# The image loop of a vision-tower kernel announces its closing branch on every engine

## The chip, the cores and the metric

One core of one Trainium2 chip runs the kernel. The metric is the device time of one execution in microseconds; lower is better. Three executions of the kernel before are on record, and one more with the profiler.

## The reference

64 images of 3 x 224 x 224 go through one layer of a tower: patch embedding into 196 tokens of 256, a gated delta-rule attention with 16 value heads, and a feed-forward part with a router. In the reference's own words, shortened:

```python
h = patches @ W_embed + b_embed + pos_embed                      # (64, 196, 256)
# attention on _layernorm(h):
mixed = silu(causal_conv(h @ W_qkv, conv_w)); z = h @ W_z
beta = sigmoid(h @ W_b); g = -exp(A_log) * softplus(h @ W_a + dt_bias)
def step(S, xs):                                                 # over the 196 tokens
    q_t, k_t, v_t, g_t, b_t = xs
    S = S * exp(g_t)[..., None, None]
    kv = einsum('bhk,bhkv->bhv', k_t, S)
    S = S + einsum('bhk,bhv->bhkv', k_t, (v_t - kv) * b_t[..., None])
    return S, einsum('bhk,bhkv->bhv', q_t, S)
o = o * rsqrt(mean(o * o) + EPS) * norm_w * silu(z)
h = h + o @ W_out
# feed-forward on _layernorm(h):
h = h + square(relu(x @ Ws1)) @ Ws2 + routed_experts(x)          # routed part weighted by trunc(prob)
```

All values are float32.

## The kernel before

Each image's 196 tokens are two chunks of 98. The 16 value heads are worked on in four groups of four heads, called pairs p = 0 to 3 in the code (NP = 4). The delta rule is solved per chunk by inverting a triangular matrix of 98 x 98: GpSimd inverts its 14 x 14 diagonal blocks (`invert`, L1071 and L1076), after a trip through DRAM that lays them out by lane (SyncE's `to_lanes` and `from_lanes`), and TensorE joins blocks in two levels (`level_y`, `level_x`). TensorE's head-wise matmuls all go through the helper `four`, whose one line is L525.

Every engine has its own program, written out by hand. It is a prologue, then slots, then an epilogue; `images` (L264 and after) lays the slots out. A slot (b, p) does the last part of pair p of image b and, between, the front part of the pair three slots ahead, inverses for those two and one slots ahead, and the output of the slot before. The order inside a slot is a written list on each engine, and the engines meet at semaphores, whose awaited values depend on b.

Image 0's four slots are written out. The four slots of images 1 to 62 are the body of a loop, `with eng.Fori(1, NI - 1) as b` at L273, one loop on each of TensorE, VectorE, ScalarE and GpSimd. Image 63's four slots are written out again. SyncE has its own such loop at L384, over images 1 to 61. A loop has a first part (its register of the image number), the body, and a closing compare-and-branch that jumps back to the body's start while images are left. No barrier stands at the closing branch: each engine takes it when it gets there.

What stands at the two sides of that branch:

- TensorE: `output` of (b, 3), chunk 1 (8 matmuls of L525), then the branch, then `solve_1` of (b + 1, 0) (8 matmuls of L525), `project` (L454, 8 matmuls), `embed` of the image after (L421, 24 matmuls), `solve_2` (L525), `turn_v` (L495), and `level_y` (L525), which reads the blocks xn that a transfer brings.
- VectorE: `coupled` (L1331) and `silu` (L1270), the branch, then `mean_squares` (L1382, L1384), `convolve` (L1261), `embedding` (L1155) with its statistics, and `read_y` (L1338).
- ScalarE: `spread_b2` (L873), the branch, then `square_o` (L911), `read_u1` (L889), `evacuate` (L820).
- GpSimd: `norms` (L1054, L1056), the branch, then `head_norm` (L1082).

ScalarE's `turn_inverse` (L880) copies the inverted blocks, and SyncE's `from_lanes` (L310, L316) sends them out and brings them back.

Of the kernel before, what the change touches and what calls it, by code (L numbers as in the profile page):

```python
# [109 lines left out]
def build(nc, t, NI):  # L110
    with ExitStack() as ctx:
# [153 lines left out]
        def images(eng, prologue, slot, epilogue):  # L265

            prologue()
            for p in range(NP):  # L270
                slot(0, p, False, NI > 1)
            if NI > 2:
                with eng.Fori(1, NI - 1) as b:  # L273
                    for p in range(NP):
                        slot(b, p, True, True)
            if NI > 1:
                for p in range(NP):
                    slot(NI - 1, p, True, False)
            epilogue()
# [13 lines left out]
        def _(sp):  # L293
# [64 lines left out]
            def slot(b, p, tail, more):  # L358
                a, i = ahead(b, p, more, 3), ahead(b, p, more, 2)
                if p == 0 and tail:  # L360
                    bring_h(b - 1)
                if p == 0 and more == 2:
                    sp.wait_ge(sem["embedded"], value(b + 1, "embedded"))
                    load_x(b + 2)
                if p == 0 and more:
                    keep_h(b + 1)
                if i:
                    from_lanes(*i)
                if a:
                    to_lanes(*a)  # L370
                if p == 1 and tail:
                    store(b - 1)
# [8 lines left out]
                for p in range(NP):  # L381
                    slot(0, p, False, (NI > 1) + (NI > 2))
            if NI > 3:
                with sp.Fori(1, NI - 2) as b:  # L384
                    for p in range(NP):
                        slot(b, p, True, 2)
            for b in range(max(1, NI - 2), NI):
# [22 lines left out]
        def _(pe):  # L410
# [356 lines left out]
            def epilogue():  # L767
# [7 lines left out]
                expert_out(b)  # L775

            images(pe, prologue, slot, epilogue)


# [29 lines left out]
        def _(act):  # L809
# [205 lines left out]
            def epilogue():  # L1015
# [4 lines left out]
                gap_exp(b)  # L1020

            images(act, prologue, slot, epilogue)

            act.wait_ge(sem["count_ready"], 1)
# [14 lines left out]
        def _(pool):  # L1039
# [79 lines left out]
            def epilogue():  # L1119
                head_norm(NI - 1, NP - 1)  # L1120
                scale_gate(NI - 1, NP - 1)
                layer_root(NI - 1, "2")

            images(pool, prologue, slot, epilogue)

            pool.wait_ge(sem["count_ready"], 1)
# [474 lines left out]
```

## Time and profile before

| | |
|---|---|
| median of 3 executions | 7185.1 us (7180.72 to 7193.26) |
| the profiled execution, its own time | 7246.18 us |
| its span, first to last instruction | 7244.3 us |
| mean granted clock of TensorE | 0.97 |
| busy: TensorE, VectorE, ScalarE, GpSimd | 95%, 75%, 48%, 40% |
| bytes moved by transfers | 378.42 MB, 52 GB/s on average |

The profile was taken of one execution, which took 61 us longer than the median. Engines are PE (TensorE's matmuls), PEld (its weight loads), DVE (VectorE), ACT (ScalarE), POOL (GpSimd) and SP (SyncE). Register, branch and semaphore instructions do not count as busy and have no rows of their own; time in which an engine waits for nothing that the profile shows is called issue.

### The profile page before, as it was taken

The page shows a single profiled execution, that of the slowest core. Times are in us where ns is not written, and L with a number is a line of the kernel's source. Part 1 is how long each engine was busy: PE and PEld are TensorE (multiplying, and loading weights), DVE is VectorE, ACT ScalarE, POOL GpSimd, SP SyncE. Part 2 cuts the span into 40 slices and gives each one's busy share as a digit, 9 for nine tenths or more (in the row PEclk, how much of TensorE's full clock was granted, in tenths as well). Part 3 has the DMA queues.
Part 4 walks back from the last instruction along what each step waited for, and adds up shares of the span by engine and source line. Part 5 has one row for each costly group of instructions (what it writes and reads, how often), then busy time and mean ns, then how long its engine had stood idle before and what let it go on. Part 6 is the DMA issues. An engine that isn't in the chain of part 4 may idle for free.

```text
span 7244.3 us, 182898 instructions
## 1 busy us (share of the span) xinstructions
PE 6865.3 (95%) x58114; PEld 6015.0 (83%) x58114; DVE 5442.9 (75%) x16029; ACT 3506.4 (48%) x10370; POOL 2910.1 (40%) x8196
## 2 busy tenths in 40 slices
PE   4999999999999999999999999999999999999998
PEld 3888888888888888888888888888888888888887
DVE  3877777777777777777777777777777777777775
ACT  2544544545445445455454454454554544444543
POOL 1444443434444344444344443444343444444442
PEclk7999999999999999999999999999999999999998
DMA  2222222222222222222222222222222222222221
GB/s 63 50 51 57 52 50 55 50 55 49 55 51 52 51 57 52 50 58 48 55 52 52 50 52 50 58 52 50 56 49 56 52 52 51 52 50 58 52 47 37
DMA packets 1278518, 378.42 MB, mean 52 GB/s; under 512 B 1236794, under 2 KB 1250004, under 8 KB 1277238
## 3 DMA queue, kind: packets, MB, share of 16 engines
q1 hardware_dynamic: 1277622, 366.40, 24.5%
q8 instruction: 572, 9.37, 0.6%
q14 instruction: 324, 2.65, 0.1%
HBM read 225.96 MB, written 140.31 MB: 51 GB/s over the span
## 4 chain that ended last, share of the span: by engine, by line
PE 86%; DMA 8%; issue 3%; DVE 1%; ACT 1%; SPq 1%; POOL 0%; ACTq 0%; DVEq 0%; POOLq 0%
PE bank L525 38%; PE bank L454 10%; PE bank L620 6%; PE bank L421 5%; PE bank L465 5%; DMA xt<-inverses 4%; DMA inverses<-inv 4%; PE bank L507 4%; PE bank L477 3%; PE bank L554 2%; PE bank L517 2%; PE bank L612 2%; PE bank L495 1%; PE bank L596 1%; PE bank L586 1%
## 5 line engine op out<-in xcount | busy, mean ns | idle before, releaser
L1338 DVE TENSOR_TENSOR y<-bank,mask 98x392 f32<-98x392 f32 x1024 | 575.7, 562 | 844.2 <-PE bank L525 842.7
L1082 POOL TENSOR_TENSOR oss<-oss,eps_head 98x8 f32<-98x8 f32 x256 | 51.3, 200 | 2673.0 <-DVE oss L1384 2673.0
L1261 DVE SCALAR_TENSOR_TENSOR yc<-bank,conv_w,yc 128x193 f32<-128x193 f32 (+2 forms) x3072 | 1054.0, 412 | 69.3 <-ACT yc L820 51.2
L525 PE MATMUL bank<-xn,mp 128*98 128x98 f32 x8192 | 932.4, 257 | 65.4 <-DMA xt<-inverses 64.2
L525 PEld LDWEIGHTS bank<-u,mp 56*98 56x98 f32 (+1 forms) x8192 | 788.2, 165 | 182.8 <-issue 124.4
L525 PE MATMUL bank<-u,mp 56*98 56x64 f32 (+1 forms) x8192 | 908.3, 253 | 4.4 <-ACT u L889 2.0
L1071 POOL TENSOR_TENSOR inv_tmp<-lanes,inv 56x12 f32<-56x12 f32 (+5 forms) x3072 | 792.4, 258 | 240.7
L525 PEld LDWEIGHTS bank<-xn,mp 128*98 128x98 f32 x8192 | 802.4, 168 | 101.2 <-DMA xt<-inverses 80.9
L454 PE MATMUL bank<-hT,w_qkv 128*128 128x196 f32 x4096 | 882.7, 364 | 0.0
L1076 POOL TENSOR_TENSOR inv<-inv,inv_tmp 56x12 f32<-56x12 f32 (+5 forms) x3072 | 775.6, 252 | 241.3 <-POOL inv_tmp L1071 0.2
L454 PEld LDWEIGHTS bank<-hT,w_qkv 128*128 128x128 f32 x4096 | 748.7, 210 | 0.0
L820 ACT ACTIVATE yc<-bank,conv_w 128x196 f32<-128x196 f32 x1024 | 379.7, 422 | 673.4 <-PE bank L454 664.5
L894 ACT ACTIVATE w_<-bank,small_c 98x256 f32<-98x256 f32 x512 | 244.0, 476 | 908.6 <-PE bank L525 902.8
L873 ACT ACTIVATE bm<-mask,b 98x98 f32<-98x98 f32 x2048 | 603.3, 367 | 121.9 <-DVE b L1297 121.8
L525 PE MATMUL bank<-rv,xt 128*98 128x64 f32 x4096 | 447.8, 254 | 176.8 <-issue 174.5
L829 ACT ACTIVATE gs<-mask,g 98x98 f32<-98x98 f32 x2048 | 601.6, 372 | 4.0 <-DVE g L1208 4.0
L525 PEld LDWEIGHTS bank<-rv,xt 128*98 128x98 f32 x4096 | 414.2, 172 | 191.9 <-issue 183.5
L1331 DVE TENSOR_TENSOR mp<-bank,eb 98x392 f32<-98x392 f32 x1024 | 531.5, 561 | 46.9
L525 PEld LDWEIGHTS bank<-w_,xt 128*98 128x98 f32 x4096 | 431.8, 173 | 64.2 <-issue 62.6
L620 PE MATMUL bank<-w_out,ogT 128*98 128x256 f32 x2048 | 455.4, 381 | 0.7 <-DVE ogT L1392 0.7
L525 PE MATMUL bank<-y,xt 128*98 128x98 f32 x4096 | 445.4, 251 | 3.5 <-DVE y L1338 3.4
L525 PE MATMUL bank<-xt,y 128*98 128x98 f32 x4096 | 446.7, 252 | 1.3 <-DVE y L1338 1.3
(160 smaller groups left out, 13919.9 us busy)
## 6 DMA issues: line engine op xcount, KB each, us to landing
blocks<-mp SPq DMA_DIRECT2D x512, 150.1 KB
xn<-inverses SPq DMA_DIRECT2D x256, 300.1 KB
xt<-inverses SPq DMA_DIRECT2D x256, 300.1 KB
xT<-in_x SPq DMA_DIRECT2D x64, 588.0 KB, 4.2
inverses<-inv SPq DMA_DIRECT2D x512, 42.9 KB
h_kept<-h_new SPq DMA_DIRECT2D x64, 196.0 KB
h<-h_kept SPq DMA_DIRECT2D x64, 196.0 KB
out<-out_t SPq DMA_DIRECT2D x64, 196.0 KB
```

Source lines behind the costliest of these rows:

```text
L421: mm = pe.matmul(bank[7][0:C, c * D:(c + 1) * D], xT[:, k, c * C:(c + 1) * C], w_embed[:, k, :], start=(k == 0), stop=(k == KP - 1))
L454: mm = pe.matmul(bank[4 + half][:, r * T:(r + 1) * T], w_qkv[:, k, tile * 128:(tile + 1) * 128], hT[:, k, :], start=(k == 0), stop=(k == K ...
L525: mm = pe.matmul(into[0:C, h_ * w:(h_ + 1) * w], lhsT(h_), rhs(h_), start=True, stop=True)
L620: mm = pe.matmul(bank[7][0:C, c * D:(c + 1) * D], ogT[:, q // 2, q % 2, c * C:(c + 1) * C], w_out[:, q, :], start=(q == 0), stop=(q == VT ...
L820: nc.scalar.activation(yc[:, 2 * half + r, :], src[:, r, :], ACT.Copy, scale=conv_w[:, tile, TAPS - 1:TAPS]).then_inc(sem["tap_ready"], 1)
L829: nc.scalar.activation(gs[:, c, h_, :], upto, ACT.Copy, scale=g[:, c, QH * p + h_:QH * p + h_ + 1]).then_inc(sem["g_spread"], 1)
L873: nc.scalar.activation(bm[:, c, h_, :], upto, ACT.Copy, scale=b2[:, c, h_:h_ + 1]).then_inc(sem["b2_spread"], 1)
L1071: nc.gpsimd.tensor_tensor(taken, over(low[:, j + 1:, j], j, 2), over(x[:, j, 0:j], n, 1), ALU.mult).then_inc(sem["inv_step"], 1)
L1076: nc.gpsimd.tensor_tensor(x[:, j + 1:, 0:j], x[:, j + 1:, 0:j], taken, ALU.subtract).then_inc(sem["inv_step"], 1)
L1261: V.scalar_tensor_tensor(yc[:, tile, late:], bank[4 + half][:, r * T:(r + 1) * T - late], w, yc[:, tile, late:], ALU.mult, ALU.add).then_i ...
L1331: V.tensor_tensor(mp[:, p, c, hs], over(bank[5 + kk][0:C, 2 * C * c:2 * C * (c + 1)].rearrange("p (r n) -> p r n", r=2), 2, 1), over(eb[:, ...
L1338: V.tensor_tensor(y[:, c], quad(bank[2 + c], C), over(mask[:, LEVEL + lv, :], QH, 1), ALU.mult).then_inc(sem["y_ready"], 1)
```

## The change

The two loops over the images are made by the same helper with one option more. With the option, each engine that runs the loop gets one more instruction, the first of every iteration, which names the loop's closing branch and says that it is likely taken, and so where the code goes on. Nothing else differs: the bodies, their order, the semaphores and their values, and the tail of each program are the same.

```diff
@@ -270,7 +270,7 @@
             for p in range(NP):
                 slot(0, p, False, NI > 1)
             if NI > 2:
-                with eng.Fori(1, NI - 1) as b:
+                with nc.Fori(1, NI - 1, engines=(eng.engine,), hint_back_edge=True) as b:
                     for p in range(NP):
                         slot(b, p, True, True)
             if NI > 1:
@@ -381,7 +381,7 @@
                 for p in range(NP):
                     slot(0, p, False, (NI > 1) + (NI > 2))
             if NI > 3:
-                with sp.Fori(1, NI - 2) as b:
+                with nc.Fori(1, NI - 2, engines=(sp.engine,), hint_back_edge=True) as b:
                     for p in range(NP):
                         slot(b, p, True, 2)
             for b in range(max(1, NI - 2), NI):
```

The loops over the images that stand in the branch for routed experts, at each program's end, are left as they are.

## Rows read from the trace of the kernel before

**Rows 1.** The page, busy time of each engine, share of the span, instructions.
```profile
PE 6865.3 (95%) x58114; PEld 6015.0 (83%) x58114; DVE 5442.9 (75%) x16029; ACT 3506.4 (48%) x10370; POOL 2910.1 (40%) x8196
```

**Rows 2.** Waits: engine, line, waited for: us in total, times, longest us.
```profile
PE bank L525 <- issue: 174.5, 61, 3.3
DVE oss L1382 <- issue: 193.9, 61, 3.9
...
PE bank L525 <- DMA xt<-inverses: 64.2, 67, 3.3
```

**Rows 3.** Chain in order of time, images 1 to 2: start us, us, what.
```profile
368.15 0.83 PE bank L525 x8
368.99 2.87 issue
371.85 0.90 PE bank L525 x8
372.75 2.18 PE bank L454 x8
374.93 6.07 PE bank L421 x24
```

**Rows 4.** The same chain, images 2 to 3.
```profile
479.23 2.81 issue
482.04 1.26 PE bank L525 x8
483.30 2.69 PE bank L454 x8
485.99 5.18 PE bank L421 x24
```

**Rows 5.** The same chain, the last time round.
```profile
7012.49 2.96 issue
...
7019.40 5.18 PE bank L421 x24
```

**Rows 6.** Stretches: us, busy of PE, PEld, DVE, ACT, POOL, PEclk, DMA share, GB/s.
```profile
366.00:372.00 6.00, 3.13 (x28) 2.16 (x26) 5.41 (x18) 3.55 (x11) 0.00 (x0) 1.00 0.38 74
372.00:378.00 6.00, 6.00 (x27) 5.08 (x28) 2.33 (x7) 1.13 (x3) 1.80 (x2) 0.72 0.43 97
262.00:268.00 6.00, 6.00 (x44) 5.18 (x45) 5.29 (x13) 3.65 (x12) 0.20 (x1) 1.00 0.50 123
458.00:462.00 4.00, 2.57 (x27) 2.21 (x25) 3.89 (x11) 1.35 (x4) 2.04 (x3) 1.00 0.83 174
```

**Rows 7.** The chain where the loop is entered, images 0 to 1.
```profile
262.76 1.53 PE bank L525 x16
264.29 1.38 PE bank L454 x8
265.67 5.18 PE bank L421 x24
```

**Rows 8.** The page, queues that bring instructions: packets, MB, share of engines' span.
```profile
q8 instruction: 572, 9.37, 0.6%
q14 instruction: 324, 2.65, 0.1%
```

**Rows 9.** VectorE in order of time: start, us, what [idle before <-releaser].
```profile
266.82 0.68 DVE L1382 TENSOR_REDUCE oss<-osq 98x8 f32<-98x512 f32 x1
270.98 0.69 DVE L1155 TENSOR_TENSOR h_new<-bank,pos_b 98x512 f32<-98x512 f32 x1 [1.27 <-PE bank L421]
375.16 0.69 DVE L1382 TENSOR_REDUCE oss<-osq 98x8 f32<-98x512 f32 x1 [3.03 <-issue]
381.12 0.69 DVE L1155 TENSOR_TENSOR h_new<-bank,pos_b 98x512 f32<-98x512 f32 x1 [2.29 <-PE bank L421]
```

**Rows 10.** ScalarE and GpSimd after their branch, images 1 to 2.
```profile
372.79 0.39 ACT L889 ACTIVATE u<-bank 98x256 f32<-98x256 f32 x1 [2.03 <-PE bank L525]
376.12 0.20 POOL L1082 TENSOR_TENSOR oss<-oss,eps_head 98x8 f32<-98x8 f32 x1 [11.04 <-DVE oss L1384]
```

**Rows 11.** TensorE where the loop falls through, images 62 to 63.
```profile
7124.43 0.86 PE L525 MATMUL bank<-rv,xt 128*98 128x64 f32 x8
7129.08 0.93 PE L525 MATMUL bank<-xn,mp 128*98 128x98 f32 x8 [0.59 <-DMA xt<-inverses]
```

## The prediction, made before the changed kernel was run

> **What bounds the kernel now.** I read the page first. TensorE is busy for 6865 of 7244 us [rows 1], so it is the engine that sets the end, and the question for every edit is whether TensorE gets work sooner or does it faster. Next come the waits, grouped: of TensorE's own idle time in the run two entries are large, 64.2 us in 67 pieces for a transfer (xt from inverses), and 174.5 us in exactly 61 pieces that nothing in the profile releases ("issue"), at most 3.3 us each [rows 2]. VectorE has the like: 193.9 us in 61 pieces ahead of one reduction, L1382 [rows 2]. The number tells what they are. There are 64 images; the loop runs over images 1 to 62, so its closing branch is taken 61 times, and once it falls through. 174.5 / 61 is 2.86 us per image.
>
> The chain of waits shows the place. The last matmuls of an iteration (L525, output of pair 3) end at 368.99, then comes 2.87 us of issue, then solve_1 of the next image, a projection (L454) and the 24 embedding matmuls (L421), done at 381.00 [rows 3]. The next image repeats it: 2.81 us from 479.23 [rows 4]; the last time it is 2.96 us [rows 5].
>
> The gap has a tail. From its end to the end of the embedding are 381.00 - 371.85 = 9.15 us [rows 3], 491.17 - 482.04 = 9.13 us [rows 4] and 7024.58 - 7015.45 = 9.13 us [rows 5]. The granted clock explains it: 1.00 up to the gap, 0.72 from 372 to 378 [rows 6], so part of that stretch ran at the lower of the two levels, 1.2 GHz. What the same instructions cost without the gap the trace shows too. The first iteration is entered by running on from the code ahead of it, with no taken branch: the last 8 matmuls of the slot before and the 8 of solve_1 stand as one piece of 1.53 us, the projection takes 1.38 and the embedding 5.18, ending at 270.85 [rows 7]; the granted clock is 1.00 from 262 to 268 [rows 6]. With 0.83 us for the 8 output matmuls [rows 3], they begin at 262.76 and end at 263.59, so this stretch is 7.26 us; with 0.83 for the 8 of solve_1 itself it would be 0.83 + 1.38 + 5.18 = 7.39. I take 7.39, the more careful. The tail of a gap is thus 9.14 - 7.39 = 1.75 us.
>
> **What the change does, part by part.** (1) The bodies are the same. The closing branch of the image loop is announced at the loop's top on TensorE, VectorE, ScalarE, GpSimd and SyncE. The trace shows that loop code is brought in afresh: the two instruction queues moved 572 and 324 packets, 9 and 5 for each of 62 iterations with 14 left over for either [rows 8], so on two engines the loop is not held. That fits the two engines that show a stall, TensorE and VectorE; the pairing is my inference. If the first line of the loop is there when the branch is taken, the stall goes. TensorE: 61 x 2.86 = 174.5 us. The announcement comes a whole iteration (some 110 us) ahead, and 572 packets in 7244 us are one per 12.7 us, so there is time for the fetch.
>
> (2) The clock's tail goes with the gap: 61 x 1.75 = 106.8 us. Bounds: nothing, if the clock fell for another reason, and 1.75 as measured. I take the whole, because the one loop top without a gap has the clock at 1.00 throughout [rows 6, 7], and since a window in which TensorE is idle for 4.00 - 2.57 = 1.43 us, in more than one piece and at another place, keeps 1.00 [rows 6]: it is the long gap that goes with the dip, and the loop has only this one.
>
> (3) What is late next. VectorE ends an iteration some 3 us behind TensorE: at 375.16 - 3.03 = 372.13 [rows 9] against 368.99. In image 1, where neither stalls, its reduction starts at 266.82 with no idle time, and VectorE then still waits 1.27 us for the embedding's result [rows 9]; with its stall, and with TensorE late too, it waits 2.29 us in image 2 [rows 9]. So if both announcements work, VectorE is covered by 1.27 us and costs nothing. ScalarE shows no stall: its wait of 2.03 us is for solve_1's matmuls [rows 10]. GpSimd waits 11.04 us there for VectorE [rows 10]. So for these two and SyncE the announcement has nothing to win, and nothing to lose below those waits. The transfer that TensorE waits for once an image (64.2 us in all) starts from ScalarE's copy of inv, which follows TensorE's own late work in the slot; it moves along with TensorE, so I leave it whole.
>
> (4) The announcement itself is one more instruction per engine and iteration, not shown in the trace. At TensorE it stands between two matmul groups where the queue runs on: at the one untaken branch, the last, the matmuls follow one another without idle time (solve_1 at 7124.43) [rows 11], branch, register work and waits included. The cover is the work already queued at TensorE when the branch is reached. I take nothing. Uncovered, its price lies between one step of a matmul group, 0.83 / 8 = 0.10 us [rows 3] or 6 us in the run, and the whole stall, which would be rival C. Below nothing is excluded for the instruction by itself, as it adds work only.
>
> (5) The last iteration falls through although the branch was announced. If the fetch then went to the loop's top, the code behind it is missing, once on each engine: at TensorE 2.86 + 1.75 = 4.6 us, less the 0.59 us for which it waits for a transfer soon after [rows 11]: 4 us, between 0 and 4.6.
>
> **The sum** for the profiled execution: 7246.2 - 174.5 - 106.8 + 4 = 6968.9 us, or 3.83% less. The median of the runs shown is 7185.1, 61 us under the profiled time, so the stalls may be shorter there; I carry the share over: 7185.1 x 0.9617 = 6910 us.
>
> **The rivals.**
> A. TensorE's stall goes, VectorE's stays (3 us each time). Then its reduction starts 3.0 us later in the pattern of image 1, which leaves 3.0 - 1.27 = 1.8 us of delay on h_new and y, of which TensorE has some slack (it has a projection and output matmuls before it needs more). Between 0 and 1.8 us an image come back: 6910 to 7020, middle 6965. For it: the two engines' code comes over two queues with packets of different size (9.37 MB / 572 = 16 KB, 2.65 / 324 = 8 KB) [rows 8], so what works on one need not on the other. Against it: both are announced as early.
> B. The stall goes and the clock dips anyhow: 7246.2 - 170.5 is 7075.7, scaled 7016 us. Image 1 speaks against it.
> C. The announcement does nothing: 7185 us, with the small instruction at most 7190. What speaks for it: the trace only shows fetches that follow code in order, 9 packets for each time through TensorE's loop, and a stall at each jump; no row has a fetch that knows of a jump. The Trainium skill, page "Runtime: NRT & Kernel Launch", section "Instruction fetch mechanics", goes this way: the prefetch is purely sequential, and a taken branch out of the held window forces a fetch before execution goes on. By that rule the time would stay at 7185. The stall in the trace agrees with its second half; on the first half no run so far bears.
> D. Slower: the line announced is fetched at once, at the top, and takes the place of the line that TensorE needs next. Then TensorE stalls once more an image, after the first stretch of code, and the early line is gone again when the branch comes. Price: 61 x 4.61 = 281 us in the profile, 279 scaled: 7464 us. It decides as soon as the fetch of the announced line is not held back until the branch comes near. For it: TensorE's loop takes 9 packets an image, so it cannot be held whole. Against it: such an announcement would never help a long loop. Where the early line survives and only the order changes, one stall replaces the other and the time is 7185, counted with C.
>
> **How the numbers follow.** Forecast 0.66, A 0.11, B 0.05, C 0.13, D 0.05. The forecast's own range is 6865 to 6955: the stalls seen are 2.81 to 3.3 us, some stretches may be longer than the three read, and the unprofiled runs are 61 us shorter, so up to 40 us either way. To hold 8 in 10 the range takes in A and B: 6865 to 7020, with 0.82. C and D are left out. A measurement here can tell about 0.2% (14 us) from no change. Faster by more than that: forecast, A and B, 0.82; the same: C, 0.13; slower: D, 0.05.
>
> **What would show each step.** Step 1: the 61 pieces of issue ahead of L525 are gone, and the period from one loop top to the next falls from 479.23 - 368.99 = 110.2 us [rows 3, 4] to about 105.6. Step 2: the granted clock stays at 1.00 after the loop's top, and the chain has 1.38 and 5.18 us for projection and embedding there. Step 3: no idle time of VectorE ahead of L1382, and some 1.3 us ahead of L1155. Step 5: one gap near the end, at the fall-through. The prediction is wrong if the pieces of issue are still 61 (C), if they move to another line (D), or if the waits for h_new or y grow on TensorE (A).

## The result, and the profile after

| | before | after |
|---|---|---|
| median | 7187.7 us (7180.7 to 7193.3, 4 runs) | 6915.9 us (6910.2 to 6920.7, 4 runs) |
| profiled execution, its own time | 7246.2 us | 6913.4 us |
| span | 7244.3 us | 6911.4 us |
| mean granted clock of TensorE | 0.970 | 0.989 |

The ratio is 0.9622, 95% interval 0.9605 to 0.9639. The forecast was 6910 us; the time is 6 us above it. The forecast of the profiled execution alone, 6969, was 56 us too high.

The page of the kernel after, busy times and the queues that bring instructions (they answer to [rows 1, 8]):

```profile
PE 6718.7 (97%) x58114; PEld 5890.6 (85%) x58114; DVE 5433.4 (79%) x16029; ACT 3488.0 (50%) x10370; POOL 2944.6 (43%) x8196
...
q8 instruction: 23, 0.38, 0.0%
q14 instruction: 19, 0.16, 0.0%
```

Its waits (engine, line, waited for: us in total, times, longest us); for [rows 2] there is now:

```profile
PE bank L525 <- DMA xt<-inverses: 44.7, 63, 3.3
```

TensorE's 61 pieces of issue and VectorE's 61 are gone. The chain at the first taken branch, where [rows 3] had the gap, and the stretch with its clock ([rows 6]):

```profile
363.22 1.53 PE bank L525 x16
364.75 1.38 PE bank L454 x8
366.13 5.18 PE bank L421 x24
```

```profile
363.00:369.00 6.00, 6.00 (x43) 5.14 (x40) 5.71 (x14) 3.11 (x10) 0.86 (x2) 1.00 0.65 154
```

The same lengths stand there as at the first entry of the loop in [rows 7]. VectorE in order of time, for [rows 9]: no idle time ahead of the reduction, and 1.44 us to spare at the embedding:

```profile
367.10 0.68 DVE L1382 TENSOR_REDUCE oss<-osq 98x8 f32<-98x512 f32 x1
...
371.43 0.69 DVE L1155 TENSOR_TENSOR h_new<-bank,pos_b 98x512 f32<-98x512 f32 x1 [1.44 <-PE bank L421]
```

So far as forecast. One line of the page isn't: the instruction queues moved 23 and 19 packets in place of 572 and 324. The code isn't fetched in time now; in the steady loop it isn't fetched at all.

The span fell by 332.9 us. Of that 174.5 are the issue [rows 2], 6865.3 - 6718.7 = 146.6 are TensorE's busy time for the same 58114 matmuls, which is the clock, and 64.2 - 44.7 = 19.5 are waits for the transfer. TensorE's remaining idle time grew by 7.7 us.

### The profile page after: what moved, and what is told of

Read it like the earlier page. It is cut to its first block, busy times and chain, and to the rows that moved or that the text cites. A ratio compares the mean times of both kernels' runs of the same rounds, so it can differ in the third digit from the quotient of the medians.

```text
span 6911.4 us, 183207 instructions
## 1 busy us (share of the span) xinstructions
PE 6718.7 (97%) x58114; PEld 5890.6 (85%) x58114; DVE 5433.4 (79%) x16029; ACT 3488.0 (50%) x10370; POOL 2944.6 (43%) x8196
## 4 chain that ended last, share of the span: by engine, by line
PE 87%; DMA 8%; DVE 2%; ACT 1%; issue 1%; SPq 1%; POOL 0%; ACTq 0%; DVEq 0%; POOLq 0%
PE bank L525 39%; PE bank L454 9%; PE bank L620 6%; PE bank L465 5%; PE bank L421 5%; DMA xt<-inverses 4%; PE bank L507 4%; DMA inverses<-inv 4%; PE bank L477 3%; PE bank L554 3%; PE bank L517 2%; PE bank L612 2%; PE bank L495 2%; PE bank L596 1%; PE bank L586 1%; PE bank L481 1%
## 5 line engine op out<-in xcount | busy, mean ns | idle before, releaser
L525 PE MATMUL bank<-xn,mp 128*98 128x98 f32 x8192 | 929.0, 256 | 47.1 <-DMA xt<-inverses 44.7
L454 PE MATMUL bank<-hT,w_qkv 128*128 128x196 f32 x4096 | 801.1, 339 | 0.0
L454 PEld LDWEIGHTS bank<-hT,w_qkv 128*128 128x128 f32 x4096 | 676.1, 193 | 0.0
L525 PEld LDWEIGHTS bank<-w_,xt 128*98 128x98 f32 x4096 | 424.8, 170 | 64.2 <-issue 62.6
L525 PE MATMUL bank<-rv,xt 128*98 128x64 f32 x4096 | 430.9, 248 | 4.6 <-DVE rv L1374 3.9
L525 PE MATMUL bank<-w_,xt 128*98 128x64 f32 x4096 | 432.9, 250 | 1.1 <-ACT w_ L894 1.1
```

What stands on the lines that cost most here:

```text
L454: mm = pe.matmul(bank[4 + half][:, r * T:(r + 1) * T], w_qkv[:, k, tile * 128:(tile + 1) * 128], hT[:, k, :], start=(k == 0), stop=(k == K ...
L525: mm = pe.matmul(into[0:C, h_ * w:(h_ + 1) * w], lhsT(h_), rhs(h_), start=True, stop=True)
```

## The experiments

All edits are against the kernel after, unless said otherwise. Ratios are to the kernel before on the same chip.

### Which engine's announcement is worth what

```diff
-                with nc.Fori(1, NI - 1, engines=(eng.engine,), hint_back_edge=True) as b:
+                with nc.Fori(1, NI - 1, engines=(eng.engine,), hint_back_edge=eng is nc.tensor) as b:
```

with SyncE's loop not announced either; its mirror image has `eng is not nc.tensor` and SyncE announced; a third has `eng is nc.tensor or eng is nc.vector`.

> Only TensorE's image loop announces its branch; VectorE, ScalarE, GpSimd and SyncE run theirs as before. Theory 1 (TensorE sets the time, VectorE's stall is covered): 6916 to 6925 us, with VectorE's 61 pieces of issue ahead of L1382 still there (some 190 us in all) and its wait for h_new's embedding shrunk from 1.4 us to nothing. Rival (VectorE's late start reaches TensorE): its 3.0 us less the 1.3 to 1.4 us that it has to spare, up to 1.7 us an image, 61 x 1.7 = 104 us: up to 7020 us. The 8 KB packets of the second instruction queue should stay at some 324 and the 16 KB ones fall to some 23 if the first queue is TensorE's and the second VectorE's.

> The mirror image: VectorE, ScalarE, GpSimd and SyncE announce, TensorE does not. Theory 1: nothing is won, 7180 to 7190 us, TensorE's 61 pieces of issue (174 us in the profile) stay and the clock still dips after them; VectorE's pieces go. Rival (a part of the gain comes from the other engines): each tenth of it would be 27 us under 7188.

> Only TensorE and VectorE announce. Theory 1 (the other three were held anyway and have nothing to win): the same as the changed kernel, ratio 0.962, the same 23 and some 19 packets. Rival (ScalarE, GpSimd or SyncE add to it): above 0.964.

Measured: TensorE alone 0.9711 (0.969 to 0.9733); all but TensorE 1.0022 (1.001 to 1.0034); TensorE and VectorE 0.9625 (0.9609 to 0.9641). Waits with TensorE alone:

```profile
DVE oss L1382 <- issue: 185.7, 61, 3.5
...
DVE h_new L1155 <- PE bank L421: 10.6, 3, 7.0
```

VectorE's stall is not covered once TensorE's is gone: the time to spare at the embedding is used up, and (0.9711 - 0.9622) x 7165.6 = some 64 us come back, 1.05 us an image (the two ratios are from two chips; the two profiled executions differ by 6946.9 - 6911.4 = 35.5 us). Rival A was the right one for this kernel; theory 1, that VectorE is covered, fell. TensorE waits longer for what VectorE makes: 20.9 us for y in place of 8.4, and 19.9 us for rv ahead of L465 in place of 0.6. The same stall costs nothing while TensorE has its own: announcing on the other four engines alone wins nothing, if it doesn't lose the 0.2% that the interval shows. Two announcements do all of it, as far as 0.2% can be told. The queues sort themselves too: with TensorE alone they move 23 and 324 packets, in the mirror image 572 and 19, so in this loop the 16 KB blocks are TensorE's and the 8 KB blocks VectorE's.

The mirror image is also a second look at TensorE's stall. Its span is 7157.9 us; 164.8 us of issue in 61 pieces, 6818.5 us busy, 26.6 us of waits for the transfer. Against the kernel after that is 164.8 + 99.8 - 18.1 = 246.5 us, the whole difference of the spans.

### Held, or fetched in time?

If announcing lets a loop stay in the engine's store of code, why did the loop not stay without it? TensorE's body has 1926 instructions. I count the code in blocks, the packets in which it comes: 16 KB each for TensorE, 256 instructions (for this count see the page cited below), so the body is 7.5 blocks. My theory H: without an announcement the fetch goes on behind the closing branch by one block; 8 blocks and that one make 9, as [rows 8] has them, and a store of 8 that gives up its oldest block then never has the one that comes next (in what order blocks are given up is my inference; no run shows it). So a body of 7 blocks should be held without any announcement. I cut the body to 1782 instructions (terms of three products left out), took TensorE's announcement away, and only moved the loop's first instruction (`head_slot` is its place in a block). Both kernels leave out the same terms and so do not return the reference's values; they are for timing only:

```diff
+                with nc.Fori(1, NI - 1, engines=(eng.engine,), hint_back_edge=eng is not nc.tensor,
+                             head_slot={nc.tensor.engine: 0} if eng is nc.tensor else None) as b:
...
-                    for k in range(KP):
+                    for k in (0, KP - 1):
...
-                    for k in range(KD):
+                    for k in (0,):
...
-                    for q in range(VT):
+                    for q in (0, VT - 1):
```

and the same with `100` for `0`.

> TensorE does not announce its loop; the other four engines do. TensorE's body is cut from 1926 to 1782 instructions, which is under 7 blocks of 256, and its first instruction is placed at the start of a block. Left out: half of the terms of the q, k and v projection, two thirds of the embedding's and three quarters of the output projection's, so the time is some 14 us an image shorter by itself, as far as another engine does not take over. Theory H (without an announcement the fetch runs one block past the loop's end, and what counts is whether body plus that block fit into 8): 7 + 1 = 8, so the loop is held, some 30 packets of 16 KB in all, no pieces of issue on TensorE, without any announcement. Rival (an unannounced taken branch always costs a fetch): 61 pieces of issue and 8 packets an iteration, 500 in all.

> The same program, instruction for instruction, with TensorE's loop placed 100 instructions into a block, so that it touches 8 blocks, 9 with the one behind it. The same terms are left out as in the run at the start of a block. Theory H: the blocks come in again in every iteration (9 x 62 = 558 packets of 16 KB), 61 pieces of issue of 2.5 to 3 us, and up to 61 x 4.5 = 272 us over the run with 7 blocks, less where another engine sets the time. Rival (placement does not matter): both runs the same.

Measured: 0.9372 (0.9352 to 0.9391) and 0.962 (0.9604 to 0.9636). The page of the first, then of the second, then TensorE's wait in the second (the first has no such row):

```profile
q8 instruction: 21, 0.34, 0.0%
```

```profile
q8 instruction: 571, 9.36, 0.6%
```

```profile
PE bank L526 <- issue: 171.8, 61, 3.3
```

The same instructions, moved by 100 places, bring 550 packets and 61 stalls back, and cost 6918.5 - 6742.7 = 176 us, with 171.8 us of issue in the profile. That is 2.9 us a stall in place of the (7187.7 - 6915.9) / 61 = 4.5 of the whole work. The likely reason is that in these kernels VectorE takes part in setting the time: TensorE waits 457.4 us for y in the first and 365.5 in the second, so part of each stall lies beside a wait that is there anyhow. Theory H held in its packets and its pieces of issue, and the 176 us lie below its "up to 272". The 14 us an image that the work left out should have taken off did not come: 6915.9 - 6742.7 = 173 us are 2.7 us an image, the rest taken over by waits such as the 457.4 us for y.

The one block too many can be seen in the transfers themselves. At the first time round the loop, the kernel before has a transfer of code at 357 to 358.5 us, while TensorE is still some 11 us from the stall, and another at 368.5 to 370, where the stall is (one packet of 0.02 MB on q8 each). The kernel after has neither: from 340 to 365 us its queue of TensorE's code moves nothing. I read the first of the two as the block behind the loop, the second as the loop's own first block, which by then has to come again.

The Trainium skill, page "Advanced Engine Details and Errata", section "ISA Cache", gives TensorE 128 KB of code and 256 instructions to a 16 KB line; worked out from these figures, as an estimate, that is 8 lines, and the runs agree: a loop of 8 blocks is held, one of 8 and the block behind it is not. The same section says that only 2 lines are held; for TensorE the runs show 8, and that decides. It gives the others 32 KB; VectorE's packets are 2.65 MB / 324 = 8 KB and not 16 KB, and its body of 394 instructions, 3.1 blocks if such a block is 128 instructions, went from 5 packets an iteration to none.

### A loop that can't be held

```diff
-                with nc.Fori(1, NI - 1, engines=(eng.engine,), hint_back_edge=True) as b:
-                    for p in range(NP):
-                        slot(b, p, True, True)
+                with nc.Fori(1, NI - 1, 2, engines=(eng.engine,), hint_back_edge=True) as b:
+                    for image in (b, b + 1):
+                        for p in range(NP):
+                            slot(image, p, True, True)
```

once with `False` on all five engines, once as shown, and once as shown with `head_slot` 100 for TensorE and 60 for VectorE. SyncE's loop keeps one image an iteration.

> The loop's body is two images (31 iterations, 30 taken branches), nothing announced. The work is the same; TensorE's body is some 3850 instructions in place of 1926. Theory 1 (each taken branch costs 272 / 61 = 4.46 us in the timed runs): 7188 - 31 x 4.46 = 7050 us, and 30 pieces of issue on TensorE. Rival (what costs is code coming in at all, not the branch): 7188 us or more, as all code still comes in. ScalarE and GpSimd, now at 453 and 484 instructions, may show such a stall of their own for the first time.

> The same body of two images, announced on every engine. In the changed kernel with one image per iteration the instruction queues moved 23 and 19 packets in place of 572 and 324: the loop was held, and nothing was fetched in time or late. A body of two images is some 15 blocks of 16 KB for TensorE against 8. Theory H (an announcement helps only as far as it lets the loop stay held): the stalls are as without it, 7050 us. Theory P (the announced block is also fetched in time where the loop cannot be held): no pieces of issue, 6916 us give or take 10, with some 500 packets of 16 KB moved.

> The body of two images, announced on every engine, as in the run that kept 27 pieces of issue on TensorE (40.8 us) and 30 on VectorE (96.2 us); new is only where the loops lie: TensorE's begins 100 instructions into a block of 256, VectorE's 60 into a block of 128. TensorE's body is 15 blocks and some 13 instructions, VectorE's 6 blocks and 3, so before their closing branches stood only just inside their last blocks; now they stand some 113 and 63 instructions into them. Theory Q (the announced block is asked for when the engine gets to the block that holds the branch, so it comes in time only if the branch lies well inside): all pieces of issue go on both engines, ratio 0.962 to 0.964, with some 510 packets of 16 KB still moved. Rival (an announcement for a loop that cannot be held saves part of a stall at best, wherever it lies): as before, 0.969, 27 and 30 pieces.

> The changed kernel itself, on the same chip as the runs beside it, so that they stand against it directly: ratio 0.962 again.

| | ratio | TensorE's issue | VectorE's issue | 16 KB packets |
|---|---|---|---|---|
| not announced | 0.9839 (0.9817 to 0.9861) | 90.8 us, 30 | 95.2 us, 30 | 540 |
| announced | 0.9687 (0.9665 to 0.9708) | 40.8 us, 27 | 96.2 us, 30 | 511 |
| announced and placed | 0.9642 (0.9623 to 0.966) | 10.6 us, 10 | none | 511 |
| one image, announced | 0.9614 (0.9598 to 0.963) | none at the branch | none | 23 |

Half the taken branches, not announced, win 1 - 0.9839 = 0.0161, somewhat less than half of the 0.0378 of the change. The forecast of 0.981 lies just outside the interval, and the rival's 7188 us or more is out. ScalarE has a stall for the first time (20.2 us in 11 pieces ahead of L912, which in the other kernels is L911). Of the announced pair neither theory held as written: TensorE's stall shrank to 1.5 us and VectorE's stayed whole. The packets again say what is fetched: 540 = 17 x 31 + 13 without the announcement, 511 = 16 x 31 + 15 with it, one block less an iteration. Not announced, two transfers stand right ahead of TensorE's first stall (from 469.36 us on), one at 467 to 468 us and one at 468 to 469.5. Announced, only one is left there. I read the first as the block behind the loop, which the announcement replaces by the loop's first block.

What tells the stalls of the announced kernels apart is where the branch lies. The transfers of 2 us, first of the announced kernel, then of the placed one, at the same iteration:

```profile
q8 instruction: 1, 0.02, 2.9%
```

```profile
q8 instruction: 1, 0.02, 3.0%
```

The first is of 470 to 472 us, and TensorE stands idle from 471.67 to 473.22; the second is of 468 to 470 us, and the matmuls behind the branch begin at 474.17 with no idle time:

```profile
473.22 1.21 PE L526 MATMUL bank<-rv,xt 128*98 128x64 f32 x8 [1.55 <-issue]
```

```profile
474.17 0.86 PE L528 MATMUL bank<-rv,xt 128*98 128x64 f32 x8
```

So an announced block is not asked for at the top of the loop. It comes in about when the engine gets to the block that holds the branch; this is my reading of the two places tried. For TensorE my count ahead of the run was off: its long body has 3838 instructions in the trace and not twice 1926 and one, so it is 2 short of 15 blocks of 256, and where it began unplaced I did not set. But 16 packets an iteration say that it touches 16 blocks, and the transfers close ahead of the branch say that it ends early in the last. VectorE's body of 771 is 6 blocks of 128 and 3. Unplaced, the branch came too soon after. With the branch some 100 and 60 instructions in, the stall is gone on VectorE and down to 10 pieces on TensorE, and the interval just meets that of one image an iteration. Two places of each loop were tried and no third, so how far inside its block a branch must lie stays open.

### Does the clock fall for the gap?

Everything announced, nothing fetched, and a wait for VectorE put where the stall was; the longer and the shorter:

```diff
+                if p == 0 and tail:
+                    pe.wait_ge(sem['v_ready'], value(b, 'v_ready', 3))
                 solve_1(b, p, 0)
```

```diff
+                if p == 0 and tail:
+                    pe.wait_ge(sem['o1_ready'], value(b - 1, 'o1_ready'))
                 solve_1(b, p, 0)
```

> The changed kernel (all engines announced) with one wait more: at each loop top TensorE waits for VectorE's last operation of the iteration before (v_ready, L1270), which ends some 3.1 us after TensorE's last matmul. No code is fetched; only an idle gap as long as the old stall is put where the old stall was. Theory 1 (the gap itself lets the clock fall, whatever made it): 3.1 us plus a tail of 1.8 to 2.4 us, 62 times, 300 to 340 us over the changed kernel, a ratio to the kernel before of 1.004 to 1.010, and a granted clock under 1.00 after each gap. Rival (the dip belongs to the fetch or to the time in the image): the gap alone, 62 x 3.1 = 192 us, a ratio of 0.989, clock 1.00.

> The same with a shorter gap: TensorE waits at each loop top for o1_ready (L1378), which ends some 1.0 us after its last matmul. Theory 1 with a dip only after the long gap: 62 x 1.0 = 64 us over the changed kernel, a ratio of 0.971, clock 1.00 after the gap. Rival (any gap at this place costs the tail too): 62 x (1.0 + 1.8) = 174 us more, a ratio of 0.986.

Measured: 1.0125 (1.0108 to 1.0142) and 0.9789 (0.9768 to 0.981). The waits and TensorE in order of time of the longer one, then its stretch with the granted clock (last figures: clock, DMA share, GB/s):

```profile
PE bank L525 <- DVE vb L1272: 219.0, 63, 3.7
```

```profile
381.26 1.34 PE L525 MATMUL bank<-rv,xt 128*98 128x64 f32 x8 [3.56 <-DVE vb L1272]
382.40 2.81 PE L454 MATMUL bank<-hT,w_qkv 128*128 128x196 f32 x8
```

```profile
380.00:386.00 6.00, 4.74 (x21) 4.54 (x22) 1.60 (x4) 1.12 (x3) 2.04 (x3) 0.72 0.50 95
```

A gap that has nothing to do with code makes the same dip to 0.72. The kernel is (1.0125 - 0.9622) x 7194 = 362 us slower than the one after: 219.0 us of gaps and 6876.9 - 6718.7 = 158.2 us more busy time for the same matmuls, 2.5 us to a gap of 3.5 (together 377 us, against 7283.8 - 6911.4 = 372 us between the two profiled spans). The gap was longer than the 3.1 I had read, so the cost is above my range, but its two parts are what theory 1 says, and the rival's 0.989 is out.

The shorter gap fits neither forecast. It cost (0.9789 - 0.9622) x 7194 = 120 us, 86.3 us of gaps (63 of 1.37 us) and 40.9 us of busy time. Two stretches of the same image:

```profile
354.00:360.00 6.00, 5.25 (x33) 5.00 (x32) 4.71 (x13) 0.65 (x3) 2.82 (x5) 0.72 0.40 70
376.00:382.00 6.00, 5.11 (x30) 4.44 (x31) 5.32 (x14) 1.75 (x4) 2.04 (x3) 1.00 0.71 154
```

The first dips after a wait of 0.75 us for the transfer, the second doesn't after 1.37 us. A short gap costs the tail in some images and not in others. What decides it I leave open.

## Why the prediction was right, and where it was not

- Step 1, TensorE's stall goes with the announcement: right, the whole 174.5 us went (a size that I had read from the profile; in the mirror image the stall was 164.8). The reason given for it was wrong. That the loop isn't held is so in the kernel before; I took it to stay so, and wrote that there is time for the fetch. There is no fetch to be in time: the overrun by one block was what kept the loop from being held, and without it 8 blocks fit. That is also why rivals C and D, both of which reason from a loop that has to be brought in each time, had nothing to stand on. [rows 8] had the number to see it by, 9 packets for a body of 7.5 blocks; I read it as a price and not as one too many. The rule of the Trainium skill that I had set beside rival C (page "Runtime: NRT & Kernel Launch", section "Instruction fetch mechanics", purely sequential prefetch) describes the kernel before, down to the block too many; with an announced branch the runs show otherwise, 23 packets for 572.
- Step 2, the clock: right in kind, shown by the gap without a fetch. Forecast 106.8 us; 146.6 between the two profiles and 99.8 (1.64 to a gap) against the mirror image. The argument that a window with 1.43 us of idle time keeps 1.00 was weak: in the shorter-gap kernel a stretch with a 0.75 us wait shows 0.72.
- Step 3, VectorE covered by 1.27 us once both are announced: right, 1.44 in the profile after; the sum needed both announcements, as the run with TensorE alone shows. ScalarE, GpSimd and SyncE have nothing to win: right (0.9625 against 0.9622). The transfer's wait was to stay whole at 64.2 us; it is 44.7 here and 26.6 to 47.8 in the other kernels with one image an iteration and no terms left out, the mirror image, in which TensorE announces nothing, being lowest. It varies more from one execution to the next than I can lay at the change.
- Step 4, the announcement's own instruction costs nothing: right within what can be seen: no idle time stands between the matmuls of the piece at 363.22.
- Step 5, the last iteration: right in kind, wrong in place, and incomplete. The untaken branch itself costs nothing; the stalls come some us later, at blocks behind it, and each engine that announced can have one. In the waits of the last image of the kernel after:

```profile
DVE o L1371 <- issue: 2.4, 1, 2.4
ACT xt L885 <- issue: 1.8, 1, 1.8
```

  TensorE has none in this execution, but in a second profile of the same kernel it has, behind the fall-through:

```profile
6798.78 0.60 PE L495 MATMUL bank<-ident,vb 128*98 128x128 f32 x4 [3.41 <-issue]
```

  The same piece is there once with TensorE alone (3.7 us), with TensorE and VectorE (4.5) and with the shorter gap (2.0), and in no kernel in which TensorE doesn't announce. VectorE's and ScalarE's are in the mirror image too, and neither is in the kernel with TensorE alone. So the 4 us that I put at TensorE are its price in some executions, and VectorE's and ScalarE's pieces I had left out. From the transfer's arrival to the end this execution takes 6911.4 - 6789.35 = 122.1 us, against 7244.3 - 7129.08 = 115.2 [rows 11]: 7 us, where I had 4; it is one execution of each, and how much of the 7 the two pieces make I did not separate.
- The range: I gave its ground as up to 40 us either way, but 6865 to 6955 is 45 either way of 6910. It changes nothing in the outcome.
- The scaling: the sum for the profiled execution was 56 us too high and the median 6 us too low. The profiled execution of before was itself 58.5 us above its median (its stall, clock and transfer terms all exceed those of the mirror image: 174.5 to 164.8, 6865.3 to 6818.5, 64.2 to 26.6), and after is not. Carrying over the share of a sum that I had taken too small on an execution that was too slow made two errors cancel; the closeness of 6910 to 6916 is in part luck.

No version that leaves nothing out ran faster than the kernel after. The one with TensorE and VectorE announced and the other three engines left alone ties with it.

## What to carry to other kernels

Look for pieces of issue whose count is the number of taken branches, and compare the packets of the instruction queues with the loop's length in blocks: packets every iteration mean that the loop isn't held. Announce the closing branch on every engine that shows such a stall, not only on the one that sets the time, since the second engine's stall comes through when the first one's is gone. If the loop fits, that ends the fetching; if it doesn't, where the branch lies in its block matters, as the two kernels of two images show; and a body that is one block short of the store was held with no announcement at all, so that a hundred instructions of placement were worth 2.5%.

## What was not expected of the hardware

- A loop of 8 blocks on TensorE is brought in whole on every iteration for want of one place: 572 packets against 23. The same instructions in 7 blocks: 21 packets, unannounced.
- An announced block comes in near the end: in a body of two images its packet is in the window 470 to 472 us for a branch whose matmuls should have followed at 471.67, not 200 us earlier at the loop's top.
- Idle gaps of 3.5 us made by a wait cost TensorE 2.5 us more each at the lower clock, the 2.7 us stalls of the mirror image 1.64 us; gaps of 1.4 us cost 0.65 us on average.
- An announced branch that falls through costs nothing where it stands, but the engines that announced pay at later blocks: ScalarE 1.8 us, VectorE 2.4, and TensorE 3.4 in one of two profiles of the kernel after.
